# Attention of 128 tokens split into two halves of keys, with a new order of all engines' blocks

**Trace summary.** One profiled execution on the slowest core, in us unless ns is written; L12 is line 12 of the kernel. 1 busy time (PEld: TensorE's weight loads), 2 busy tenths in 40 slices (PEclk: granted clock), 3 DMA queues, 4 the chain that ended last, 5 costly groups with the idle time before them and its releaser, 6 DMA issues.

```text
span 244.0 us, 5779 instructions
## 1 busy us (share of the span) xinstructions
PE 230.3 (94%) x2010; PEld 175.3 (72%) x2010; DVE 182.1 (75%) x903; ACT 121.5 (50%) x271; POOL 96.9 (40%) x108
## 2 busy tenths in 40 slices
PE   6899998989899999999999999999999998999893
PEld 6688975766578677867777777777777774556793
DVE  2789357538966996699659965997599769949663
ACT  3687435577276256716671667166712660254010
POOL 7300572468269125912592249224932320002120
PEclk9999999999999999999999999999999999999999
DMA  5999308015002610161016101710100110003011
GB/s 134 339 378 349 151 6 266 1 18 201 12 3 50 212 51 6 43 218 45 11 47 215 45 13 46 215 45 13 43 3 25 33 43 3 0 3 89 10 46 43
DMA packets 20049, 21.18 MB, mean 87 GB/s; under 512 B 6452, under 2 KB 11572, under 8 KB 20020
## 3 DMA queue, kind: packets, MB, share of 16 engines
q1 hardware_dynamic: 20020, 20.81, 27.0%
HBM read 18.71 MB, written 2.10 MB: 85 GB/s over the span
## 4 chain that ended last, share of the span: by engine, by line
PE 74%; DVE 15%; issue 3%; ACT 3%; DMA 2%; SPq 1%; POOL 1%; DVEq 0%; ACTq 0%
PE bank L1030 12%; PE bank L1035 11%; PE bank L1031 10%; PE bank L1091 5%; PE bank L1118 5%; DVE thrown L725 5%; PE bank L1041 4%; PE bank L1057 4%; PE bank L1132 3%; PE bank L1134 3%; PE bank L1133 3%; PE bank L1084 2%; DMA stage_d<-base_t 2%; PE bank L1098 2%; PE bank L1267 2%
## 5 line engine op out<-in xcount | busy, mean ns | idle before, releaser
L725 DVE CUSTOM_DVE_ANT_0 thrown<-bank,causal 128x128 f32<-128x128 f32 x256 | 56.2, 287 | 0.2
L359 POOL TENSOR_TENSOR cond_w_lo<-cond_raw,cond_w_hi 128x512 fp32r<-128x512 f32 x28 | 35.3, 1289 | 22.8 <-ACT cond_w_hi L442 22.8
L379 POOL TENSOR_TENSOR rope_b<-rope_a,rope_b 128x128 f32<-128x128 f32 (+1 forms) x16 | 16.3, 1018 | 38.1 <-DVE rope_b L777 38.1
L442 ACT ACTIVATE max_rows<-bank,own_p 128x128 fp32r<-128x128 f32 x32 | 9.1, 370 | 26.0 <-PE bank L1067 26.0
L388 POOL TENSOR_TENSOR x_bias<-x,bias_row 128x512 f32<-128x512 f32 x8 | 10.2, 1280 | 29.8 <-DVE out_sb L898 28.4
L1030 PE MATMUL bank<-qkv_w_hi,c_t_hi 128*128 128x512 f32 (+1 forms) x64 | 21.3, 350 | 0.6 <-DVE c_t_lo L662 0.5
L725 DVE DVE_READ_ACCUMULATOR2_ANT neg_max<- 128x1 f32 x256 | 21.4, 84 | 0.0
L1030 PE MATMUL bank<-fused_w_hi,late 128*128 128x324 f32 (+2 forms) x68 | 21.2, 325 | 0.0
L1031 PE MATMUL bank<-qkv_w_lo,c_t_hi 128*128 128x512 f32 (+1 forms) x64 | 20.5, 337 | 0.0
L1031 PE MATMUL bank<-fused_w_lo,late 128*128 128x324 f32 (+2 forms) x68 | 19.9, 306 | 0.0
L400 POOL TENSOR_TENSOR out_sb<-stage_b,x_bias 128x324 f32<-128x324 f32 x5 | 4.4, 883 | 37.0 <-ACT stage_b L442 37.0
(11 more groups left out here) (163 smaller groups left out, 642.5 us busy)
## 6 DMA issues: line engine op xcount, KB each, us to landing
cond_raw<-cond_w_t SPq DMA_DIRECT2D x7, 1024.0 KB, 5.6
xt_raw<-x_t SPq DMA_DIRECT2D x8, 256.0 KB, 5.9
x_nat<-x SPq DMA_DIRECT2D x8, 256.0 KB, 2.7
out<-out_sb SPq DMA_DIRECT2D x8, 256.0 KB, 2.2
stage_d<-base_t SPq DMA_DIRECT2D x4, 256.0 KB, 4.5
cond_raw<-cond_w_t SPq DMA_DIRECT2D x4, 256.0 KB, 4.3
stage_b<-w SPq DMA_DIRECT2D x4, 256.0 KB, 5.3
stage_a<-w_q SPq DMA_DIRECT2D x4, 256.0 KB, 5.4
```

The source lines that it names most:

```text
L359: pool.tensor_tensor(cond_w.lo[:, k, :], cond_raw[:, k, :], f32(cond_w.hi[:, k, :]), ALU.subtract).then_inc(cond_lo, 1)
L379: pool.tensor_tensor(qk[:, at:at + w], rope_a[:, at:at + w], rope_b[:, at:at + w], ALU.add).then_inc(qk_ready, 1)
L442: return nc.scalar.activation(out, in_, ACT.Copy, scale=scale)
L725: nc.vector.tensor_tensor_reduce(thrown[:, p % 2, j, e, :], s_ps[j][:, at:at + P], causal[:, :], -1.0, -MASKED, ALU.add, ALU.min, neg_max[ ...
```

**Old kernel.**

| | before |
|---|---|
| median time | 246.1 us |
| span of the profiled execution | 244.0 us |
| TensorE matmul (PE) busy | 230.3 us, 94% |
| TensorE weight load (PEld) busy | 175.3 us, 72% |
| VectorE (DVE) busy | 182.1 us, 75% |
| ScalarE (ACT) busy | 121.5 us, 50% |
| GpSimd (POOL) busy | 96.9 us, 40% |
| chain that ended last | PE 74%, DVE 15%, issue 3%, ACT 3%, DMA 2% |

**Task.**

```python
c = x @ weight[ids].T                          # a 512x512 matrix chosen per batch
q, k, v = rope(c @ Wq), rope(c @ Wk), c @ Wv
scores = where(causal, -inf, q @ k.T)          # a query sees itself and earlier keys
ctx = softmax(scores / sqrt(16)) @ v
x1 = x + ctx @ Wo
y = x1 @ W.T + (x1 @ lora_A[ids2]) @ lora_B.T * 0.5
out = x1 + y @ W_base.T + b_base + (mixture of 8 experts of rank 16, top 2) * 2
```

**Change tried.** Tokens are cut into an early half and a late half of 64. Queries lie as [half, head of the group, 64], keys as [half, head of the pair, 64]. `score` has four blocks of 128 query rows: two early ones against 128 columns of early keys, two late ones against 256 columns. The transposed part runs by halves of the keys `h`, both heads of a pair together on 128 rows: early keys against all 512 query columns, late keys against the 256 late ones. The mask is added after the passes, on the diagonal blocks alone, by products of `after` (which key is later) and `here` (which token it is). `context` uses tiles of 64 rows by 32 columns, eight in place of four. `copy_v` and the exponentials follow. All engines have a new order of blocks; some, for two of the engines:

```diff
 # tensor engine
+            def score(t, b):
...
+                elif b == 3:
+                    pe.wait_ge(maxed, HEADS * t + 3 * HEADS // 4)
+                at, width = block_at[b], block_width[b]       # (0, 128, 256, 0), (128, 128, 256, 256)
                 for n, (query, key) in enumerate(passes(q_t[t % 2], k_pad[t % 2])):
                     for j in range(PAIRS):
-                        mm = nc.tensor.matmul(s_ps[j][:, at:at + 2 * P], query[tile_rows(j), p, :],
-                                              key[tile_rows(j), :, :], start=(n == 0), stop=(n == 2))
+                        mm = nc.tensor.matmul(s_ps[j][:, at:at + width], line(query)[tile_rows(j), b * P:(b + 1) * P],
+                                              line(key)[tile_rows(j), 0:width], start=(n == 0), stop=(n == 2))
...
-            def mask_t(t, e):
-                for j in range(PAIRS):
-                    for b in range(PAIRS):
-                        nc.tensor.matmul(s_ps[j][tile_rows(b), :], ident_b[tile_rows(j), tile_rows(j)],
-                                         later_b[tile_rows(j), b, :].unsqueeze(1).broadcast_to([TILE, PER, P]),
-                                         start=True, stop=False)
+            def passes_t(t, h):
+                width = score_width[h]                        # (512, 256)
...
+                        nc.tensor.matmul(s_ps[j][:, 0:width], line(key)[tile_rows(j), h * P:(h + 1) * P],
+                                         line(query)[tile_rows(j), D - width:D], start=(n == 0), stop=False)
+            def mask_t(t, h):
+                for u in range(2):
+                    for j in range(PAIRS):
+                        nc.tensor.matmul(s_ps[j][:, 0:2 * P],
+                                         after[tile_rows(j), u, :, :].rearrange("p e s -> p (e s)"),
+                                         here[tile_rows(j), u, :].unsqueeze(1).broadcast_to([TILE, PER, HALF_T]),
                                          start=False, stop=False)
...
-                    mm = nc.tensor.matmul(ctx_ps(r, e)[tile_rows(j), :], v_ones[r % 2][e][:, j, :, :], probs_t[e][j],
-                                          start=True, stop=True)
+                for h in range(2):
+                    for j in range(PAIRS):
+                        pe.wait_ge(exped, 8 * r + PAIRS * h + j + 1)
+                        for e in range(2):
+                            mm = nc.tensor.matmul(ctx_ps(r, e)[tile_rows(j), D - score_width[h]:D],
+                                                  v_ones[r % 2][h][half_rows(e), j, :, :],
+                                                  probs_t[h][j][half_rows(e), :], start=(h == 0), stop=(h == 1))
...
+            for t in range(2, LAST - 1):
+                f, r, q, g = t + 1, t - 1, t - 2, t + 2
+                condition(f, range(2))
+                score(t, 0)
+                score(t, 1)
+                score(t, 2)
+                condition(f, range(2, KT))
+                ffn_low_half(q, 1, right_ps(q))
+                ffn_rank(q, 1, right_ps(q))
+                transpose_hidden(q)
+                transpose_c(f)
+                finish_ffn(q)
+                context(r)
+                score(t, 3)
+                project_q_high(f)
+                project_kv_high(f)
+                project_q_low(f)
+                transpose_maxima(t)
+                project_kv_low(f)
+                passes_t(t, 0)
+                mask_t(t, 0)
+                less_maxima(t, 0)
+                project_out(r)
+                passes_t(t, 1)
+                mask_t(t, 1)
+                less_maxima(t, 1)
+                transpose_x1(r)
+                transpose_qk(f)
+                ffn_high(r, 0, left_ps(r), ks=range(KT // 2))
+                ffn_high(r, 0, left_ps(r), ks=range(KT // 2, KT))
+                project_low(r)
+                ffn_low_half(r, 0, left_ps(r))
+                ffn_high(r, 1, right_ps(r))
+                ffn_rank(r, 0, left_ps(r)).then_inc(gates_done, 1)
 # vector engine: maxima of both halves of the keys at once, `owns` behind the first splits
-            owns()
             split_rank()
...
+                    scores = s_ps[j][:, at:at + width].rearrange("p (a e s) -> p a e s", a=h + 1, e=2)
...
+                        nc.vector.tensor_tensor_reduce(thrown[:, b % 2, j, e, 0:width // 2]
+                                                       .rearrange("p (a s) -> p a s", a=h + 1),
+                                                       scores[:, :, e, :], causal[:, 1 - h:2, :], -1.0, -MASKED,
+                                                       ALU.add, ALU.min, neg_max[:, j, 2 * b + e:2 * b + e + 1]
```

More of the change, by code:

```diff
@@ L123, in build_program @@
         own_max = sb("own_max", [P, 2])
-        pick_max = [sb(f"pick_max{e}", [P, P], F32R) for e in range(2)]
+        pick_max = sb("pick_max", [P, 2, HALF_T], F32R)
         rope_cos = sb("rope_cos", [P, HD])
@@ L136, in build_program @@
         qk = rope_b
-        q_t = [pair(f"q_t{i}", [P, PER, P]) for i in range(2)]
-        k_pad = [pair(f"k_pad{i}", [P, 2, P]) for i in range(2)]
-        v_ones = [[sb(f"v_ones{i}{e}", [P, PAIRS, 2, HD]) for e in range(2)] for i in range(2)]
+        q_t = [pair(f"q_t{i}", [P, 2, PER, HALF_T]) for i in range(2)]
+        k_pad = [pair(f"k_pad{i}", [P, 2, 2, HALF_T]) for i in range(2)]
+        v_ones = [[sb(f"v_ones{i}{h}", [P, PAIRS, 2, HD]) for h in range(2)] for i in range(2)]
         waited = sb("waited", [1, PER])
         thrown = sb("thrown", [P, 2, PAIRS, 2, P])
-        later = thrown[:, 0, :, 0, :]
+        later = thrown[:, 0, 0:2, 0, :].rearrange("p u (e s) -> p u e s", e=2)
         neg_max = sb("neg_max", [P, PAIRS, 2 * PER])
@@ L147, in build_program @@
         max_rows = sb("max_rows", [P, PER, P], F32R)
-        probs_e = [stage_a, stage_d]
-        probs_t = [[t[:, j * D:(j + 1) * D] for j in range(PAIRS)] for t in probs_e]
+        probs_h = [stage_a, stage_d]
+        probs_t = [[t[:, j * D:j * D + D - h * D // 2] for j in range(PAIRS)] for h, t in enumerate(probs_h)]
         turned = [sb(f"turned{e}", [P, D // TILE, 2, HD]) for e in range(2)]
@@ L343, in tables @@
-                pool.wait_ge(tables_made, 2 + PAIRS)
+                for a in range(2):
+                    pool.wait_ge(tables_made, 1 + a)
+                    pool.affine_select(out=causal[half_rows(a), 1, :], in_=causal[half_rows(a), 1, :],
+                                       compare_op=ALU.is_ge, fill=MASKED, base=0, pattern=[[-1, HALF_T]],
+                                       channel_multiplier=1).then_inc(tables_made, 1)
+                for j in range(PAIRS):
+                    pool.wait_ge(tables_made, 3 + j)
+                    pool.affine_select(out=later[tile_rows(j), :, :, :], in_=later[tile_rows(j), :, :, :],
+                                       compare_op=ALU.is_ge, fill=MASKED, base=0,
+                                       pattern=[[TILE, 2], [0, 2], [-1, HALF_T]],
+                                       channel_multiplier=1).then_inc(tables_made, 1)
@@ L344, in tables @@
+                pool.wait_ge(tables_made, 3 + PAIRS)
                 for i in range(2):
-                    for e in range(2):
-                        pool.memset(v_ones[i][e][:, :, 1, :], 1.0).then_inc(zeroed, 1)
+                    for h in range(2):
+                        pool.memset(v_ones[i][h][:, :, 1, :], 1.0).then_inc(zeroed, 1)
                 pool.memset(max_cols[:, :, 2:4, :], 0.0).then_inc(zeroed, 1)
@@ L435, in _ @@
-            for r in (LAST - 1, LAST):
-                split_a(r)
-                add_bias(r)
+            split_condition(1, 0)
+            add_rotated(0, rope_k, D, KV)
+            split_condition(1, 1)
+            split_condition(1, 2)
+            add_rotated(0, rope_q, 0, D)
+            split_condition(1, 3)
+            split_xt(1)
+            split_condition(2, 0)
+            split_condition(2, 1)
+            split_condition(2, 2)
+            split_condition(2, 3)
+            add_rotated(1, rope_q, 0, D)
@@ new lines, in _ @@
+            add_rotated(1, rope_k, D, KV)
+            split_xt(2)
+            split_output()
+            split_xt(3)
+            add_rotated(2, rope_q, 0, D)
+            add_rotated(2, rope_k, D, KV)
+            split_condition(3, 0)
+            split_condition(3, 1)
+            split_a(0)
+            split_experts()
+            split_condition(3, 2)
+            split_condition(3, 3)
+            for t in range(2, LAST - 1):
+                f, r, q, g = t + 1, t - 1, t - 2, t + 2
+                split_a(r)
+                split_condition(g, 0)
+                add_bias(q)
+                add_x_base(q)
+                add_out(q)
+                add_rotated(f, rope_q, 0, D)
+                add_rotated(f, rope_k, D, KV)
+                split_xt(g)
+                split_condition(g, 1)
+                split_condition(g, 2)
+                split_condition(g, 3)
@@ L439, in _ @@
```

(287 more changed lines are left out.)

343 lines of the change are left out of this document (109 added, 234 removed).

**Outcome.** The edit saved 3.8% of the run time.

The kernel after takes 237.22 us (median of 4 runs, 237.01 to 237.4) beside 246.05 us: a ratio of 0.9622, with a 95% interval of 0.9589 to 0.9655. The span of the profiled execution fell from 244.0 to 235.4 us.

The account below looks back on a forecast made before the run. TensorE was taken to bound the kernel where the change acts. Savings of 1.5 us per batch, 12 for eight, adjusted for head and end, were taken as 11.6: 246.1 - 11.6 = 234.5 us, range 229.5 to 241.

Parts of the forecast that it names:

- TensorE bounds the rounds: Middle rounds: TensorE busy for all of 24.70 us, so the change is worth what it takes off TensorE.
- The transposed scores save 0.68 us per batch: Transposed scores on TensorE, both heads of a pair: 2.98 us falls to 2.30 by halves of keys, saving 0.68.
- The context saves 0.49 us: Context on TensorE, per batch: 1.98 us becomes 0.99 plus 0.50 if both heads' 64-row tiles run side by side.
- The strongest way to the other side: Context tiles take turns, costing 2.97 instead of 1.49 per batch; order uncovers half a microsecond per round: about 250 us; slower 0.06.
- The row-major scores save 0.33 us: Row-major scores on TensorE, per batch: two of four blocks half as wide, 0.32 instead of 0.49 us each.
- VectorE shrinks by about 1 us and still fits: VectorE in a round: half the 287 ns maxima read 64 columns, 20.01 us shrink by about 1, fitting in 23.2.
- The order hides the rest: All rounds: TensorE's savings count in full as long as the new order hides the other work; no size given.
- The head may be a microsecond shorter: Head of the kernel: VectorE no longer begins with work waiting for GpSimd's tables, maybe worth a microsecond.
- Not all of the last two batches' gain arrives: Last 43 us: TensorE busy for only 36.6, so some gain is lost; shorter maxima and exponentials give part back.

**Why the forecast held, and which of its steps failed.**

The kernel became 8.8 us faster (246.05 to 237.22 us, ratio 0.9622); forecast were 11.6, to 234.5. The main cause: TensorE, busy throughout the rounds, no longer multiplies late keys with early queries in the transposed scores and the context, and VectorE's early maxima, at half width, leave it free to run that much faster. Undone one at a time, the first costs 7.1 us (244.29), the second 5.9 (243.15); both undone, the kernel takes 251.33 us, 5 us more than before the change (249.44, still 3.5 more, in the one execution with the full granted clock). So the savings are worth 12 to 14 us in this arrangement, and the arrangement (order, mask behind the passes, tiles) takes 3.5 to 5 of them back.

- **TensorE bounds the rounds, so each microsecond taken off it counts.** Right as far as it went. With late keys by early queries put back on TensorE alone, rounds went from 23.87 to 24.67 us and the total rose by 7.1, close to eight times the 0.9 us per batch that the blocks in the trace had shown. But eight times the 0.83 us that a round lost are only 6.6 of the 8.8 us. Part of the rest is a wait of 1.02 us for VectorE's maxima ahead of the fourth conditioning, there before the change and gone after it, which the forecast had no term for. So the total came nearer to the forecast than the rounds alone would have brought it, and that part is luck.
- **The transposed scores save 0.68 us per batch.** Block starts in the timelines give 0.63, but two errors in it nearly cancel. By the chain of work that ended last, both masks together cost 0.47 us where 0.60 was taken, and the passes of the late keys, with half the columns of 0.90 us, 0.55 where 0.45 was.
- **The context saves 0.49 us, if the two heads' 64-row tiles run side by side.** They do: sixteen products over 512 columns took 0.89 us, where eight on 128-row tiles had taken 0.99, and both halves together saved 0.53. The strongest way to the other side, tiles that take turns, didn't come about. Side by side alone is worth little; leaving out half of the second half's columns is what pays.
- **The row-major scores save 0.33 us.** This term was mis-sized: the four blocks went from 1.82 to 1.80 us by their starts, which saves 0.02. Groups of four products over 32 rows follow each other after 0.11 to 0.12 us at 128 and at 256 columns, so halving the columns had next to no effect; with the early blocks at 256 columns again, rounds took 23.88 us instead of 23.87 and the kernel 237.82 us. The Trainium skill, "TensorE: Matmul & The Clock Gate", section "LDWEIGHTS (loading the stationary operand)", gives the time of a weight load as its columns over 1.2, in ns, whatever the rows: an estimated 107 ns for 128 columns. The trace agrees in so far as these groups, and their weight loads, start 0.11 us apart; that the loads set this pace was not tested alone.
- **VectorE shrinks by about 1 us and still fits.** The size was right (sixteen instructions of 219 instead of 287 ns), and VectorE did fit. The ground for it failed: "fits" was taken from the busy time, 20.01 of 24.70 us, as if VectorE had 4 us to spare, and its shrinking got no term in the sum, when it was in fact nearly half of the cause. With these maxima at their old width VectorE is late: rounds take 24.41 us, the first stretch grows by 2.1 and the last by 1.8 us; of the 2.1 an estimated 1.5 are a lower granted clock that followed TensorE's wait (products over 512 columns then started 0.43 us apart instead of 0.23). Moving the instruction that TensorE then waited for ahead of four maxima left 242.91 us and rounds of 24.28 to 24.38; the wait went to the maxima themselves. VectorE's busy share doesn't show this: the maxima stand between the expert gates, for which TensorE delivers the inputs late in one round, and the hidden values and scores that TensorE asks for early in the next. There the kernel after has an estimated half a microsecond of room, where the sixteen wider maxima need 1.07.
- **The order hides the rest.** It was given no price. In a round everything but attention grew by 0.35 us: conditioning in two pieces 2.86 to 3.07, transposes of x1 and of queries and keys 1.22 to 1.34, output projection 2.86 to 2.94. Conditioning now goes into and out of the small tiles of the scores in its middle; two further such breaks per round, put in as an experiment, cost 0.30 us each, so the 0.21 is near that. Behind the transposes the chain goes through ScalarE's copy of x1, from 143.08 to 143.69 us, and TensorE goes on at 143.73. Neither was taken away to test it.
- **The head may be a microsecond shorter, since VectorE no longer waits for GpSimd's tables.** It isn't: the first scores start at 34.50 us, before at 34.02. TensorE waits for the split of the first weights in both, 0.41 and 0.55 us before and 1.09 and 1.01 after.
- **Not all of the last two batches' gain arrives.** From the start of the eighth conditioning to the end the kernel took 64.91 us before and 63.89 after. The new order moves two score blocks and some feed-forward products into this stretch, so the share that was lost there was not isolated.

Whether another order would keep the two savings without its price was not tried.

**What to carry to other kernels.**

An engine that is busy for less than 80% of a round (VectorE here: 18.27 of 23.82 us) can still be near its limit, when its work lies between a late result and an early need of the engine that bounds; put its old work back alone, and see whether the round moves. Halving the columns of small products may win nothing (0.11 us per group here with 128 columns, 0.11 to 0.12 with 256); look at the distance of the groups' starts before counting columns. Price a new order with the old work in it: what it costs by itself is hidden when it comes together with a saving.

**What the hardware showed that was not expected.**

- Four 32-row products with 128 columns and with 256 columns take the same 0.11 to 0.12 us per group.
- Going into and out of 32-row tiles costs about 0.3 us for each island of them between full 128-row products, measured with the score blocks set apart (0.59 us for two islands). The first full product behind an island advanced 0.33 us before the next started, and the following ones 0.23. The Trainium skill, "TensorEngine Tiling (Array Packing)", section "Key Properties", says that a change of the tiling mode drains TensorE. The lost 0.30 us per island fits that; a drain itself no run here shows.
- With VectorE's early maxima at full width, TensorE stood still for 0.69 us near 39 us and for 1.50 us up to 41.57, and the granted clock then fell from 2.4 to 1.2 GHz (0.50 of full speed from 43 to 46 us, mean 0.83 between 40 and 50). In the kernel after, waits of 0.69 and 0.72 us at that place were followed by the full clock.
